# A fused attention and mixture-of-experts block: the prologue written in another order, with a shorter series for the matrix exponentials

## The chip, the cores and the metric

One Trainium2 chip, one core of it. The metric is the time of one execution in microseconds (us), measured on the device. TensorE is called PE, VectorE DVE, ScalarE ACT, GpSimd POOL and SyncE SP, as in the profile.

## The reference

The input is 16 batches of 256 tokens with 128 channels, all float32. What matters here, cut from the reference:

```python
mod = (_silu(L0_c) @ L0_wmod).reshape(16, 6, 1, -1)         # six rows of 128 per batch
sa, ca, ga, sb, cb, gb = (mod[:, i] for i in range(6))
h = _layernorm(x) * (1 + ca) + sa
x = x + ga * attention(h)          # 16 heads of 8 channels, softmax over 256 tokens, then wo
h = _layernorm(x) * (1 + cb) + sb
x = x + gb * ffn(h)

def _rotate(x, gens):              # in ffn: the six experts' output, times four matrices
    for i in range(4):
        x = x @ expm(gens[i])      # gens[i] is 128 x 128
    return x
```

`expm` is computed by scaling and squaring: each generator is divided by a power of two, the exponential of the small matrix comes from a power series, and the result is squared as often as it was halved. The attention and the feed-forward network (six experts of which each token takes two, a dense part and a gate) make up the rest.

## The kernel before

Everything is written out for five engines, each with its own list of instructions and semaphores between them. The work has two halves. The attention runs in steps, one per batch (`step(b, f, u)`, where f is the step's number; f is -4 to -1 before the first batch is complete). In step f each engine walks through 16 slots n, one per head: PE computes the scores of batch f+1 (`scores`, line 879, for the row maxima, which DVE takes at line 1310) and the transposed scores of batch f (`scores_t`, line 885, which ACT exponentiates at line 652); `pv` (line 789) multiplies with the values. At fixed slots (the table `SLOT`) stand the steps of other batches: batch f+4 is normalised (statistics on DVE, lines 1324 and 1329, the rest on POOL, lines 495 to 501), batch f+3 is turned, modulated and projected (lines 920, 657, 932, 667, 940, 676), its q and k are split in two parts (lines 348 and 350), and SP copies them into `stacks` with eight transfers (`stack_dma`, line 382). Buffers of `stacks` have to be filled with ones and zeros once, and `v_blocks` with zeros and a column of ones.

So before batch 0 can be worked on there are three steps (f = -4, -3, -2) in which the first batch and the second are normalised and projected, and step -1, which takes the maxima of batch 0 only. Before that the modulation rows are computed: `c` goes through silu, is turned, and multiplied with the whole of `wmod`; DVE takes the results in `modulations`. `keep_busy` is a run of matmuls of ones with ones whose result is not used.

The series is a Horner scheme with TAYLOR = 10: ten products (`horner`, line 839), each four matmuls of 128 x 128 (one per generator), each followed by `series` on DVE (line 1169). Four of them stand in step -1 and six in step 0 (`SERIES_AT`). Then one squaring stands in each step (`square_turn`, `turn_rot`, `square`, `take_square`): the 15 steps 0 to 14 hold squarings 1 to 15, and the 16th is in step 15 beside the first block of the feed-forward network, in bank `smax_bank[1]`. The feed-forward half follows with 8 blocks of 512 tokens.

The order on every engine is the order of the program; nothing reorders it. `need(eng, sem, v)` is a wait, `settle` is an increment that orders nothing here.

## Time and profile before

| | |
|---|---|
| median of 3 runs | 532.11 us (528.0 to 533.5) |
| the profiled execution | 530.51 us |
| its span, first to last instruction | 528.8 us |
| PE busy | 506.4 us (96%) |
| DVE busy | 432.5 us (82%) |
| ACT busy | 313.9 us (59%) |
| POOL busy | 213.4 us (40%) |
| mean granted PE clock | 0.987 of full speed |

The profile was taken in an execution of 530.51 us, so 1.7 us lie outside its span. Busy time of PE counts matmuls whose ends are modelled and which overlap, so a PE that is 96% busy is not one at its peak. The idle time of an engine that is not the one waited for costs nothing.

### The profile page before, as it was taken

What the parts mean: (1) busy time and instruction counts of PE and PEld (TensorE: products, weight loads), DVE (VectorE), ACT (ScalarE), POOL (GpSimd) and SP (SyncE); (2) the same over time, 40 slices, a digit from 0 to 9 for tenths busy, and PEclk for the clock granted to TensorE, in tenths of its full rate; (3) what the DMA queues carried; (4) which work ended last, traced back from release to release, by engine and by line L of the source; (5) the groups of instructions that cost most, each with busy time, mean ns of one, the idle gap of its engine ahead of it and who ended that gap; (6) DMA issues with size and microseconds to landing.
All of it is one profiled execution on the core that took longest, in us unless ns stands there. A gap on an engine that the chain in (4) does not pass through costs nothing.

```text
span 528.8 us, 13981 instructions
## 1 busy us (share of the span) xinstructions
PE 506.4 (96%) x4375; PEld 403.2 (76%) x4375; DVE 432.5 (82%) x1205; ACT 313.9 (59%) x647; POOL 213.4 (40%) x333
## 2 busy tenths in 40 slices
PE   8779999999999999999999989999999999999994
PEld 7667766766766767766656688999999999999993
DVE  7758788888888888888897269898989898989745
ACT  1223577777787777777885545555555555555441
POOL 7752553334434443334244033434343434434220
PEclk9989999999999999999998999999999999999998
DMA  7732033332223333332202000020102010101000
GB/s 223 255 106 75 19 94 92 89 90 79 67 65 79 91 92 92 84 88 73 63 15 62 1 1 1 1 51 2 51 0 50 0 50 0 50 0 30 1 22 20
DMA packets 33655, 30.67 MB, mean 58 GB/s; under 512 B 3223, under 2 KB 32452, under 8 KB 33492
## 3 DMA queue, kind: packets, MB, share of 16 engines
q1 hardware_dynamic: 33620, 30.23, 20.6%
q8 instruction: 19, 0.31, 0.3%
q14 instruction: 16, 0.13, 0.1%
HBM read 10.78 MB, written 2.14 MB: 24 GB/s over the span
## 4 chain that ended last, share of the span: by engine, by line
PE 88%; DVE 7%; issue 1%; DMA 1%; POOL 1%; ACT 0%; SPq 0%; DVEq 0%; POOLq 0%; ACTq 0%
PE smax L1076 17%; PE st L1050 16%; PE smax L879 16%; PE pv L789 11%; PE pv L1050 5%; PE mx L932 3%; PE pv L828 3%; PE pv L839 2%; PE st L885 2%; PE my L940 2%; DVE row_max L1310 2%; PE mx L811 1%; PE pv L822 1%; DMA w_attn<-in_w_attn 1%; PE my L797 1%
## 5 line engine op out<-in xcount | busy, mean ns | idle before, releaser
L1310 DVE TENSOR_REDUCE row_max<-smax 128x2 f32<-128x512 f32 x256 | 165.1, 684 | 30.7 <-PE smax L879 30.0
L652 ACT ACTIVATE prob<-st 128x512 f32<-128x512 f32 x256 | 140.2, 589 | 53.8 <-PE st L885 53.2
L723 ACT ACTIVATE prob<-smax,vec_cols 128x512 f32<-128x512 f32 x128 | 87.7, 685 | 93.2 <-PE smax L1076 92.0
L1076 PE MATMUL smax<-stacks 128*128 128x512 f32 x384 | 119.7, 420 | 0.0
L1050 PEld LDWEIGHTS st<-ew_rot,prob 128*128 128x128 f32 x768 | 100.0, 191 | 9.2 <-ACT prob L723 0.8
L879 PE MATMUL smax<-stacks 60*128 60x256 f32 x512 | 102.6, 311 | 4.4 <-DVE row_max L1310 2.1
L879 PEld LDWEIGHTS smax<-stacks 60*128 60x128 f32 x512 | 71.2, 185 | 44.2 <-DVE row_max L1310 21.5
L885 PE MATMUL st<-stacks 62*128 62x256 f32 x512 | 103.1, 315 | 0.8 <-ACT prob L652 0.8
L1050 PE MATMUL st<-ew_rot,prob 128*128 128x128 f32 x768 | 101.2, 275 | 0.0
L885 PEld LDWEIGHTS st<-stacks 62*128 62x128 f32 x512 | 71.6, 186 | 3.0 <-issue 1.3
L789 PE MATMUL pv<-prob,v_blocks 128*32 128x256 f32 x1024 | 70.2, 393 | 0.0
L1076 PEld LDWEIGHTS smax<-stacks 128*128 128x128 f32 x384 | 63.5, 190 | 5.9
L1379 DVE SCALAR_TENSOR_TENSOR v_blocks<-st,w_gate,v_blocks 128x128 f32<-128x128 f32 x192 | 53.8, 342 | 11.9 <-PE st L1050 11.4
L789 PEld LDWEIGHTS pv<-prob,v_blocks 128*32 128x32 f32 x1024 | 27.1, 110 | 20.6 <-issue 1.5
L462 POOL TENSOR_SCALAR ve<-mv 128x4 f32<-128x4 f32 x16 | 3.7, 230 | 90.9 <-DVE mv L1231 90.9
L547 POOL TENSOR_TENSOR wo_gated<-w_attn,gate_b 128x128 f32<-128x128 f32 x16 | 7.3, 458 | 73.1 <-PE mx L811 57.8
L1050 PEld LDWEIGHTS pv<-w_ffn,prob 128*128 128x128 f32 x256 | 33.5, 191 | 2.7
L1050 PE MATMUL pv<-w_ffn,prob 128*128 128x128 f32 x256 | 33.7, 274 | 0.0
L495 POOL TENSOR_SCALAR var_eps<-mv 128x2 f32<-128x2 f32 x17 | 3.7, 221 | 63.6 <-DVE mv L1329 63.5
L657 ACT ACTIVATE h_t<-mx,mod_t 128x256 f32<-128x256 f32 x16 | 9.0, 564 | 24.7 <-PE mx L920 24.7
L350 POOL TENSOR_TENSOR qk_parts<-qk,qk_parts 128x512 fp32r<-128x512 f32 x15 | 19.2, 1282 | 1.2
L756 PE MATMUL st<-ones 128*128 128x128 f32 x116 | 18.0, 318 | 1.2 <-POOL neg_half L434 1.2
(219 smaller groups left out, 800.5 us busy)
## 6 DMA issues: line engine op xcount, KB each, us to landing
stacks<-qk_parts SPq DMA_DIRECT2D x128, 128.0 KB, 2.4
w_ffn<-in_w_ffn SPq DMA_DIRECT2D x1, 2051.0 KB, 16.6
gate_b<-mod_dram SPq DMA_DIRECT2D x16, 128.0 KB, 2.9
mod_b<-mod_dram SPq DMA_DIRECT2D x16, 128.0 KB, 2.9
out<-prob SPq DMA_DIRECT2D x8, 256.0 KB, 2.3
stacks<-max_rows SPq DMA_DIRECT2D x64, 8.0 KB
mod_b<-mod_dram SPq DMA_DIRECT2D x16, 64.0 KB, 3.1
w_attn<-in_w_attn SPq DMA_DIRECT2D x1, 768.0 KB, 6.1
```

The lines of the kernel that those rows point to most:

```text
L350: eng.tensor_tensor(low, qk[:], high.bitcast(F32), ALU.subtract).then_inc(split_ok, 1)
L652: act.activation(prob[:, n % 8, :], st_bank[n % 2][:], ACT.Exp, scale=SCALE).then_inc(exp_done, 1)
L723: act.activation(hid[:, c % 4, :], smax_bank[c % 2][:], ACT.Gelu, bias=b1c[:, c:c + 1]).then_inc(gelu_ok, 1)
L756: pe.matmul(st_bank[0][:, 0:P], ones[:], ones[:], start=True, stop=True)
L789: last = pe.matmul(pv_bank[r][VW * j:VW * (j + 1), 0:SEQ], v_blocks[:, u, t, 8 * r + 2 * j + i, :], prob[:, (4 * g + j) % 8, SEQ * t:SEQ * ...
L828: last = pe.matmul(bank[:, P * g:P * (g + 1)], rot_t[:, g, :], rot[:, g, :], start=True, stop=True)
L879: return pe.matmul(smax_bank[n % 2][:, SEQ * t:SEQ * (t + 1)], q_stack[row:row + TERMS, un, m, P * t:P * (t + 1)], k_stack[row:row + TERMS ...
L885: return pe.matmul(st_bank[n % 2][:, SEQ * t:SEQ * (t + 1)], k_stack[row:row + TERMS + 2, u, m, P * t:P * (t + 1)], q_stack[row:row + TERM ...
L1050: last = pe.matmul(bank[:, EMB * t:EMB * (t + 1)], hid[:, c % 4, P * t:P * (t + 1)], w, start=first and t == 0, stop=final, skip_group_che ...
L1076: last = pe.matmul(smax_bank[c % 2][:], w1_parts[:, wi, P * c:P * (c + 1)], xn_parts[:, p, xi, :], start=i == 0, stop=i == 2)
L1310: dve.tensor_reduce(row_max[:, (u + 1) % 2, place(n, u + 1)[2], :], smax_bank[n % 2][:].rearrange("p (t k) -> p t k", t=TPB), AX_X, ALU.ma ...
L1379: last = dve.scalar_tensor_tensor(out=acc[:, p, t, :], in0=st_bank[e % 2][:, EMB * t:EMB * (t + 1)], scalar=w_gate[:, p, t, e:e + 1], in1= ...
```

## The change

- **Series.** SQUARINGS goes from 16 to 15, and the factor ahead of the norm in `nrm` from 2 to 1. The ten Horner products become six: the square of the scaled generator, its cube (transposed), and a chain of four products by the cube (CHAIN = 4). The five coefficient matrices of that chain (`terms`, `gen2` and `gen3_t`, which lie in `prob`) are formed on DVE by `add_first` and `add_second` and for two of them partly on POOL by `unit`. Two of the chain's products stand ahead of step -1 and two in it; none stands in step 0.
- **Prologue.** Steps -4 to -2 are gone. In their place each engine has a list in which batches 0 and 1 are normalised and projected and batch 2 normalised. The columns of the modulation that batch 0 needs are computed first (`w_shift`, from the first 5 of 12 parts of `w_attn`, a transfer of their own); the rows that only the gates and the second half need are computed at slot 13 of step -1 (`modulation_rows`, `take_rows`) and finished at slot 5 of step 0 (`finish_rows`). Batch 0 is normalised on DVE instead of POOL after the root.
- **Fills.** The first fills of `v_blocks` and of the stacks of batch 1 go from POOL and DVE to ACT (`fill`, `clear_v`); those of batches 2 and 3 stay on POOL, in steps -1 and 0 (`init_stack`), and the eight AFFINE_SELECTs on `diag` go from step 0 to step 13.
- **Transfers.** ACT issues four of the eight transfers of stack 0. `w_ffn` is split: the half with `aw2` and `ew2` is issued after stack 0, the half with the first-layer weights at the end of step 0. `x` comes in four transfers instead of three.
- **PE beside the scores.** In step -1 each score matmul of slots 0 to 12 has a second one on the other half of the array, whose result is not used (`beside`).

```diff
-SQUARINGS = 16
-TAYLOR = 10
+SQUARINGS = 15
+CHAIN = 4
...
+        terms = [prob[:, i, :].rearrange("p (g j) -> p g j", g=NG) for i in range(CHAIN + 1)]
+        gen2, gen3_t = (prob[:, CHAIN + 1 + i, :].rearrange("p (g j) -> p g j", g=NG) for i in range(2))
...
+            sp.dma_start(w_attn[:, 0:5].rearrange("p j e -> p (j e)"), a["w_attn"][:, 0:5 * EMB]).then_inc(w_attn_in, 16)
...
+            stack_rows(sp, 0, STACK_ROWS[0:2])
+            sp.dma_start(w_ffn[:, CHUNKS * P:], a["w_ffn"][:, CHUNKS * P:]).then_inc(w_ffn_in, 16)
...
+                if f == 0:
+                    sp.dma_start(w1, a["w_ffn"][:, 0:CHUNKS * P]).then_inc(w1_in, 16)
...
+            def init_stack(v):
+                pool.memset(k_stack[:, v].bitcast(F32), 1.0).then_inc(stack_init[v], 1)
+                pool.memset(q_stack[:, v].bitcast(F32), 0.0).then_inc(stack_init[v], 1)
...
+            def unit(k, i):
+
+                pool.tensor_scalar(terms[i], gen[:], 1.0 / (3 * i + 1), None, ALU.mult).then_inc(unit_steps, 1)
+                pool.wait_ge(unit_steps, k + 1)
+                pool.tensor_tensor(terms[i], terms[i], ident4[:], ALU.add).then_inc(unit_ok, 1)
...
+            x_turn(0)
+            keep_busy(3)
+            project_qk(0, w_qk[0])
...
+            project_v()
+            pe.wait_ge(gen_t_ok, 1)
+            powers(pv_bank[0], gen_t[:], gen[:])
+            keep_busy(2)
+            pe.wait_ge(gen2_ok, 1)
+            powers(pv_bank[1], gen2, gen_t[:])
+            keep_busy(2)
+            chain(0)
+            x_turn(1)
+            keep_busy(2)
+            pe.wait_ge(w_attn_rest_in, 16)
+            project_qk(1, w_qk[1])
+            chain(1)
+            pe.wait_ge(v_ok, 1)
+            project_v()
+            keep_busy(4)
...
+                        if f == -1 and n < 13:
+                            beside(n, t)
...
-                            square_turn(SQUARINGS, smax_bank[1])
                         if n == 5:
                             logits(0, smax_bank[0])
-                            square(SQUARINGS, smax_bank[1])
...
+            def take_chain(k):
+
+                i = CHAIN - 1 - k
+                dve.wait_ge(term_steps, 5 + k)
+                dve.wait_ge(series_done, 3 + k)
+                dve.scalar_tensor_tensor(out=rot[:], in0=pv_bank[k % 2][:].rearrange("p (g j) -> p g j", g=NG), scalar=chunk_ratio(i), in1=terms[i],
+                                         op0=ALU.mult, op1=ALU.add).then_inc(series_ok, 1)
```

The order of instructions changes at three places that matter below. A row is a source line, an operation, its output, its inputs and its shape; x is a count. First POOL ahead of step -1, before: `stacks` and `v_blocks` are the fills, `xhat` the normalised batch.

```order
L501 TENSOR_TENSOR xhat<-xhat,rstd 128x256
L503 MEMSET stacks 128x2048
L504 MEMSET v_blocks 128x4096
L510 MEMSET v_blocks 128x8 x16
L512 MEMSET stacks 128x2048
L495 TENSOR_SCALAR var_eps<-mv 128x2
L497 TENSOR_TENSOR rstd<-var_eps,neg_half 128x2
```

POOL at the same place in the change, where `prob` holds the coefficient matrices:

```order
L505 TENSOR_TENSOR rstd<-var_eps,neg_half 128x2
L536 TENSOR_SCALAR prob<-gen 128x512
L538 TENSOR_TENSOR prob<-prob,ident 128x512
L503 TENSOR_SCALAR var_eps<-mv 128x2
L505 TENSOR_TENSOR rstd<-var_eps,neg_half 128x2
L511 TENSOR_TENSOR xhat<-x_keep,mv 128x256
L513 TENSOR_TENSOR xhat<-xhat,rstd 128x256
L536 TENSOR_SCALAR prob<-gen 128x512
L538 TENSOR_TENSOR prob<-prob,ident 128x512
```

The fills have left this stretch of POOL, and two coefficient matrices have come in, one ahead of batch 1's normalisation and one behind it.

Second DVE between the first modulation column and the split of batch 0 (L348 and L350), before:

```order
L1141 COPY mod_t<-mx 128x32
L1143 TENSOR_SCALAR mod_t<-mod_t 128x16
L1145 COPY mod_rows<-mx 16x384
L1146 COPY mod_rows<-my 16x128
L1148 TENSOR_TENSOR bo_sum<-my,bcast 16x128
L1150 TENSOR_SCALAR mod_rows<-mod_rows 16x128
L1153 TENSOR_SCALAR mod_tmp<-mod_rows 16x256
```

DVE in the change, from the split of batch 0 to the first maximum of step -1 (L352 is the split, L1441 the statistics of a batch, L1287 and L1296 form coefficients, L1469 takes the square, L1304 a product of the chain):

```order
L352 TENSOR_TENSOR qk_parts<-qk,qk_parts 128x2x256
L1441 BN_STATS stats<-x_keep 128x6 x2
L1446 BN_AGGR mv<-stats 128x2 x2
L1287 SCALAR_TENSOR_TENSOR prob<-gen,ident 128x512
L1469 COPY prob<-pv 128x512
L1296 SCALAR_TENSOR_TENSOR prob<-prob 128x512 x3
L1441 BN_STATS stats<-x_keep 128x6 x2
L1446 BN_AGGR mv<-stats 128x2 x2
L1304 SCALAR_TENSOR_TENSOR rot<-pv,prob 128x512
L1296 SCALAR_TENSOR_TENSOR prob<-prob 128x512
L1304 SCALAR_TENSOR_TENSOR rot<-pv,prob 128x512
L1486 TENSOR_REDUCE row_max<-smax 128x2
```

The rows of the modulation have left, and the coefficient matrices and the first products of the chain now stand ahead of the first maximum.

Third PE at the start of step 0, before: after two slots (L879 and L885) comes a product of the series (L839).

```order
L839 MATMUL pv<-rot,gen_t 128x128 x4
L879 MATMUL smax<-stacks 128x256
L885 MATMUL st<-stacks 128x256
L879 MATMUL smax<-stacks 128x256
L885 MATMUL st<-stacks 128x256
L920 MATMUL mx<-ident,xhat 128x128 x2
```

PE at the start of step 0 in the change (L1006 is the scores, L1012 the transposed scores, L859 the turn of a batch):

```order
L1006 MATMUL smax0<-stacks 128x256 [waits bo_sum_ok,mod_ok,max_in0,row_max_ok,stack_in1]
L1012 MATMUL st0<-stacks 128x256
...
L1006 MATMUL smax1<-stacks 128x256 [waits row_max_ok]
L1012 MATMUL st1<-stacks 128x256
...
L859 MATMUL mx<-ident,xhat 128x128 [waits qk_ok,xhat_ok]
L859 MATMUL mx<-ident,xhat 128x128
L1006 MATMUL smax0<-stacks 128x256 [waits exp_done,row_max_ok]
```

The products have left step 0, and its first score waits for two more semaphores (`mod_ok`, `bo_sum_ok`), those of the modulation rows.

## Rows read from the trace of the kernel before

**Rows 1.** The chain that ended last, 0 to 50 us: start us, us, what

```profile
2.61 6.13 DMA w_attn<-in_w_attn
...
10.93 4.56 DVE mod_t L1143
...
15.57 2.38 DVE mod_rows L1150
...
37.03 1.09 PE pv L839 x8
...
41.59 0.59 PE pv L1007 x4
```

**Rows 2.** Busy time by stretch: prologue, step -1, step 0, step 1

```profile
0.00:28.58 28.58, 21.00 (x133) 17.89 (x133) 21.40 (x37) 5.88 (x13) 21.64 (x53) 1.00 0.74 232
28.58:49.20 20.62, 18.84 (x110) 15.15 (x111) 14.41 (x45) 4.90 (x13) 8.12 (x13) 0.92 0.24 63
49.20:69.66 20.46, 20.37 (x187) 14.86 (x187) 15.76 (x29) 11.88 (x24) 10.98 (x20) 1.00 0.23 63
69.66:84.58 14.92, 14.92 (x165) 10.27 (x164) 13.02 (x29) 11.56 (x26) 5.60 (x12) 1.00 0.31 83
```

The columns are the stretch, its length, busy us (and count) of PE, PEld, DVE, ACT and POOL, the granted clock, the DMA share and GB/s.

**Rows 3.** Instructions in order of time: start us, us, engine, line, operation

```profile
7.25 0.18 ACT L601 ACTIVATE c_t<-mx 128x16 f32<-128x16 f32 x1
...
11.95 3.51 POOL L504 MEMSET v_blocks<- 128x4096 f32 x1
...
16.16 0.56 ACT L657 ACTIVATE h_t<-mx,mod_t 128x256 f32<-128x256 f32 x1 [8.73 <-PE mx L920]
...
16.78 1.13 PE L932 MATMUL mx<-h_t,w_attn 128*128 128x256 f32 x4
...
17.94 0.84 ACT L667 ACTIVATE qk<-mx,vec_cols 128x256 f32<-128x256 f32 x2 [1.22 <-PE mx L932]
...
18.68 0.40 ACT L676 ACTIVATE v_blocks<-my 128x256 f32<-128x256 f32 x1
...
20.80 0.69 DVE L350 TENSOR_TENSOR qk_parts<-qk,qk_parts 128x512 fp32r<-128x512 f32 x1
...
20.98 1.09 POOL L497 TENSOR_TENSOR rstd<-var_eps,neg_half 128x2 f32<-128x2 f32 x1
...
21.52 2.60 SPq L382 DMA_DIRECT2D stacks<-qk_parts  x4
...
28.42 0.71 POOL L497 TENSOR_TENSOR rstd<-var_eps,neg_half 128x2 f32<-128x2 f32 x1
...
28.98 1.03 DVE L1188 TENSOR_SCALAR gen<-gen,gscale 128x128 f32<-128x128 f32 x3
...
30.56 0.61 POOL L348 CAST qk_parts<-qk 128x512 fp32r<-128x512 f32 x1
...
31.25 1.27 POOL L350 TENSOR_TENSOR qk_parts<-qk,qk_parts 128x512 fp32r<-128x512 f32 x1
...
34.91 0.60 ACT L694 ACTIVATE gen_t<-pv 128x512 f32<-128x512 f32 x1 [2.95 <-PE pv L999]
...
38.23 0.69 DVE L1169 SCALAR_TENSOR_TENSOR rot<-pv,ident 128x512 f32<-128x512 f32 x1 [0.24 <-PE pv L839]
```

**Rows 4.** Busy time and granted clock of short stretches, columns as in group 2

```profile
18.00:23.50 5.50, 3.48 (x32) 3.29 (x30) 4.75 (x12) 1.07 (x3) 2.58 (x5) 1.00 0.46 169
...
31.00:34.30 3.30, 3.30 (x21) 3.30 (x20) 0.20 (x1) 0.56 (x1) 1.45 (x2) 0.63 0.15 39
...
290.00:292.00 2.00, 2.00 (x18) 0.73 (x15) 0.00 (x0) 0.77 (x3) 0.00 (x0) 0.50 0.00 0
```

**Rows 5.** Step 15, the last squaring: instructions in order of time

```profile
280.11 0.60 PE L822 MATMUL smax<-ident,rot 128*128 128x128 f32 x4
...
284.78 1.14 PE L828 MATMUL smax<-rot,rot_t 128*128 128x128 f32 x8
```

**Rows 6.** DMA issues of the page: KB each, median us to landing

```profile
stacks<-qk_parts SPq DMA_DIRECT2D x128, 128.0 KB, 2.4
```

490 lines of the change are left out of this document (292 added, 198 removed).

## The prediction

> **What bounds the kernel now.** I read the stretches first: how long each stage lasts and how busy each engine is in it. The prologue lasts 28.58 us, step -1 20.62, step 0 20.46, and step 1, which stands for the steady loop, 14.92 with PE busy all through [rows 2]. The steps after 1 and the eight blocks of the second half run the same instructions in both kernels, except for one squaring in step 15. So the change can win or lose only in the first 69.66 us and in step 15. Step 0 does what step 1 does, less what belongs to a batch before it, and takes 5.5 us more; PE is busy 20.37 of its 20.46 us, so it is bound by PE's work and not by a wait.
>
> Then I read the chain that ended last through the first 50 us. It begins with the 6.13 us transfer of `w_attn`, then two DVE instructions on it last far longer than their size: 4.56 us for a TENSOR_SCALAR of 16 columns and 2.38 us for one on 16 partitions [rows 1]. In order of time, POOL's fill of `v_blocks` runs from 11.95 to 15.46 us and the 4.56 us instruction ends with it, at 15.49 [rows 1, 3]. So the reader is to see a DVE instruction that stood still while POOL filled, and all that needs the modulation stood behind it. Further on the chain is PE's own work: products of the series at 1.09 us each, turns of `ew2` at 0.59 [rows 1].
>
> Last I looked at the granted clock. It is 0.63 in 31.0 to 34.3 us and 0.50 in 290 to 292 us, where it is at the lower level of 1.2 GHz, and full in 18.0 to 23.5 us, where PE is busy 3.48 of 5.50 us [rows 4].
>
> **The prologue.** I walk along the new order with the durations of before. The turned `c` is ready at 7.4 us as before (7.25 + 0.18 [rows 3]). The columns of the modulation need 5/12 of the old transfer, which landed at 8.74 (2.61 + 6.13 [rows 1]), so it no longer decides. Four small matmuls and two small DVE instructions follow, about 1.1 us; no POOL fill runs then (POOL waits for the scaled generators), so no 4.56 us: columns at 8.5. ACT fills a batch's `v_blocks` first, 1024 elements a row. No row shows it; 256 elements take 0.40 and 512 take 0.60 [rows 3], so 1.0 by the slope, and two short ones make 1.5: ACT is free at 9.0 instead of 8.5, the fill costs 0.5. Modulating 0.56, projecting 1.13, bias 0.84 [rows 3], with hand-offs: q and k of batch 0 at 11.6. DVE scales the generators until 10.7 (three of the four take 1.03 [rows 3]), forms two coefficients (0.69 each, the price of `series` [rows 3]) and splits at 12.1 to 13.3. Stack 0 goes out at 0.65 a transfer on each of two queues (2.60 for four [rows 3]) and lands 2.4 us later [rows 6], at 18 us. Before, first scores began at 28.58.
>
> But the stack does not decide, the series does. PE reaches step -1 only after it has issued the square, the cube, two chain products, and batch 1's turn and projection. One link after the other from 13.3: statistics of batch 1 and a coefficient on DVE, 1.6; copy of the square, 0.7; cube on PE 1.09; its copy on ACT 0.60; meanwhile three coefficients, 2.1; chain product 1.09, turn 0.5; modulating 0.56; projection 1.13; chain product 1.09; values 0.6 and four `keep_busy`, 1.0. With hand-offs of about 0.1 us that ends at 23.3 us. This counts no contention between DVE and POOL, and this is the unknown of the walk. DVE's coefficients (0.69) read SBUF twice, and POOL runs at the same time two `unit` pairs (0.61 by the CAST, 1.27 by the TENSOR_TENSOR of the same size [rows 3]) and two normalisations. What the rows say: POOL's root took 1.09 us where it began inside DVE's 0.69 us split, and 0.71 elsewhere [rows 3]; so it lost 0.38, about the 0.51 that was left of the split (20.80 + 0.69 - 20.98). If such a pair always waits for the other, the same walk has DVE wait 0.6 and 1.3 behind the first `unit`, and some 0.6 to 1.3 more behind the second, partly off the path: it ends at 25.2. The bounds are 23.3 and 25.2. I take 25.0, near the upper one, because both long waits in the trace [rows 1] and the stretched root look like whole waits. The prologue gives 28.6 - 25.0 = **3.6 us**. The price of ACT's own DMA issues is bounded by 2.6 (as on SP) and by nothing; ACT is not waited for until the cube's copy, at about 18.
>
> The Trainium skill, SBUF — State Buffer, section "SBUF: two separate sides", says that DVE and GpSimd share a pair of ports as an exclusive lock held for the whole instruction, and that a DVE instruction with two SBUF inputs takes it against a GpSimd one that reads SBUF. By that rule the walk ends at the upper bound, without it at the lower; the trace agrees with a lock in its 4.56 us row, and the difference would be 1.9 us of the total.
>
> **Step -1.** It now has 16 heads with a second matmul beside most of them, two products instead of four, no first turn of the generators, the same three turns of `ew2` and projection, and three small matmuls for the modulation rows. PE's work before was 18.84 us in 20.62 [rows 2], of which the stretch at clock 0.63 wasted over 1 us and some 1.7 were `keep_busy`. Taking off two products (2.2) and the first turns (0.6), and adding 1 for the rows of the modulation and 1.5 for the matmuls beside (bounded by nothing, when both run together, and by their own length), PE has 15.5. DVE had 14.41 us [rows 2]; two products' takings less (1.4), the scaling gone (1.7), a coefficient (0.7) and the copies (0.6) more make 12.6 to 14. Neither is at its bound because each head hands over twice, so 17.0; bounds 16 and 18.5. That gives 20.6 - 17.0 = **3.6 us**. Transfers do not decide here: POOL splits batch 1 at about 27, SP needs 5.2 for eight transfers and 2.4 to land [rows 3, 6], so stack 1 is there at 35 and wanted at 42.
>
> **Step 0.** Six products leave it: 6 x 1.09 = 6.5 us of PE [rows 1, 2] and 6 x 0.69 = 4.1 of DVE [rows 3]. PE is left with 20.37 - 6.5 = 13.9, DVE with 15.76 - 4.1 = 11.7 plus 1.8 for `finish_rows`, 13.5. The next limit is then neither alone but the head-by-head hand-over, and I take the length of step 1, 14.9 [rows 2]; bounds 14.0 and 17. Gain 20.5 - 14.9 = **5.5 us**. `finish_rows` has three TENSOR_SCALARs, and POOL's `init_stack(3)` (two fills) runs at about the same time, the pair of the 4.56 us row. I cost that at nothing since POOL begins its fills behind batch 4's normalisation, just after; if they coincide, it costs up to 3.6.
>
> **Step 15.** The last squaring goes: turn 0.60, products 1.14 [rows 5], which stood in PE's way: **1.5 us** (bounds 0.5 and 1.8). The eight AFFINE_SELECTs moved to POOL in step 13, `w_ffn`'s second transfer in step 0 and the later `x` cost nothing by my count: POOL is busy 5.60 of 14.92 us in a step [rows 2], and the transfers fit between the stacks.
>
> **Sum.** 3.6 + 3.6 + 5.5 + 1.5 = 14.2 us. The profiled execution of before took 530.51, so the changed kernel takes 516.3. The median of the runs shown is 532.11 and they reach from 528.0 to 533.5, so the profiled one is 1.6 below the median; I stay with 516.3. About 1% (5.3 us) is what a measurement of this kernel can tell from no change.
>
> **The rivals.**
> 1. *The clock falls in the new prologue.* Between the values of batch 0 (12.1 us) and the cube (17) PE has one product and two `keep_busy`; before, every gap was filled with 28 of them. For it: the clock fell at 31 us after PE had been thin. Against: at 18.0 to 23.5 PE was busy 63% of the time and kept full clock [rows 4]. At the lower level about 3 us of PE's path take twice as long: +3 us, 519.3.
> 2. *No lock, and the low clock of 290 us [rows 4] goes.* That is 1.9 from the lower bound, or up to 3 us from step 15, whose PE work changes: 512.8.
> 3. *A transfer or a fill takes the place of the products in steps 0 and 1*: `init_stack(3)` ahead of `finish_rows` (up to 3.6), or the 1 MB of first-layer weights ahead of the maxima of step 1 on SP's queue. Stacks of the same size take 5.2 us to issue, and the maxima are wanted some 7 us into the step: +4 us, 520.3.
> 4. *The first scores begin no earlier* because the longer list ahead of them takes what the fills gave; then only the other terms remain: 530.5 - 10.6 = 519.9.
> 5. *Slower:* the clock stays low through steps -1 and 0, where DVE is now the slower partner and PE waits each head. Then PE's 15.5 and 13.9 us take 31 and 27.8 at half rate [rows 4]: +14.0 and +12.9 against my 17.0 and 14.9, and 3 in the prologue: 516.3 + 29.9 = 546.2. It decides from about 17 us of PE work at the lower level behind the prologue's 3, when the whole gain of 14.2 is spent and the kernel falls behind. Against it: in 49.20 to 69.66 the clock was full, and `beside` keeps PE at work in step -1.
>
> **How the numbers follow.** My forecast, between 513.5 and 519, has 0.45. Rival 1 has 0.25, rival 2 0.12, rival 3 0.10, rival 4 0.05, rival 5 0.03. The range from 511.5 to 522 holds the forecast and rivals 1 to 4 with nearly all of their spread, and the bounds of the lock, of step -1 and most of step 0. All but rival 5 are faster by over 1%; partial forms of it, and rivals 1 and 3 and a slow step 0 together, leave some for no change: faster 0.93, same 0.04, slower 0.03.
>
> **What would show it.** Right: the first score at 24 to 26 us; step 0's first transposed score at 41 to 43; step 1's at 56 to 58; step 15 shorter by 1.5; the rest alike to 0.5 us. A first score at 23.3 says no lock. PE waiting for `row_max` in step 0 says that DVE bounds it. A granted clock under 0.9 in 13 to 25 us is rival 1, a DMA as releaser of a score in steps 0 or 1 is rival 3. I am wrong altogether if the steady steps change length, because something in them depends on how the early steps leave the queues.

## The result, and the profile after

| | before | changed |
|---|---|---|
| median, 20 runs each | 530.54 us (526.17 to 533.61) | 525.36 us (519.61 to 535.61) |
| ratio | | 0.9878, interval 0.9847 to 0.9909 |
| the profiled execution | 530.51 us | 530.13 us |
| its span | 528.8 us | 528.4 us |
| mean granted PE clock in it | 0.987 | 0.973 |

The kernel is faster by 1.2%, some 6 us, where the forecast was 14 and its range ended at 522. Some executions run at a lower granted clock and take over 1.5% longer than the fastest of their kernel; ratios and intervals leave them out (here six of the changed kernel's 20, the profiled one among them) and medians count them. So the first trace, 4.8 us above the median, shows more loss than a usual run has, and a second trace of the same kernel is read beside it (experiment 13, 522.71 us).

First the stretches, as in [rows 2], with the same columns: prologue, step -1, step 0, step 1 of the changed kernel, first trace.

```profile
0.00:26.35 26.35, 21.42 (x108) 18.28 (x108) 18.30 (x56) 12.36 (x25) 17.28 (x32) 0.94 0.58 161
26.35:44.48 18.13, 14.62 (x105) 10.06 (x105) 14.42 (x26) 7.49 (x19) 10.44 (x17) 1.00 0.31 78
44.48:66.87 22.39, 17.41 (x138) 11.43 (x139) 16.53 (x28) 11.68 (x24) 9.85 (x15) 0.77 0.51 115
66.87:83.17 16.30, 14.90 (x163) 10.18 (x162) 12.93 (x29) 11.55 (x26) 5.52 (x12) 1.00 0.45 135
```

Step 0 has six products less and lasts 22.39 us instead of 20.46. PE's work in it fell to 17.41 us, but it is no longer what sets the length: PE is idle for 5 us, and the granted clock of the stretch is 0.77 instead of full. Step 1, whose instructions are those of before, lasts 16.30 instead of 14.92.

The instructions of the changed kernel at these places, in order of time (start us, us, engine, line, operation; in brackets the idle time ahead of it and what ended it):

```profile
44.48 0.35 PE L1006 MATMUL smax<-stacks 60*128 60x256 f32 x1 [1.85 <-DVE bo_sum L1267]
...
50.96 0.61 POOL L513 TENSOR_TENSOR xhat<-xhat,rstd 128x256 f32<-128x256 f32 x1
51.23 3.91 DVE L1272 TENSOR_SCALAR mod_rows<-mod_rows 16x128 f32<-16x128 f32 x1
51.52 1.81 POOL L523 MEMSET stacks<- 128x2048 f32 x1
53.26 1.81 POOL L524 MEMSET stacks<- 128x2048 f32 x1
...
57.51 0.58 PE L1006 MATMUL smax<-stacks 60*128 60x256 f32 x1 [4.64 <-DVE row_max L1486]
...
69.77 0.60 SPq L418 DMA_DIRECT2D w_ffn<-in_w_ffn  x1
70.61 1.14 SPq L392 DMA_DIRECT2D stacks<-max_rows  x2
```

A TENSOR_SCALAR of 16 partitions, the first of `finish_rows`, takes 3.91 us: it begins inside the last instruction of POOL's normalisation (L513), behind which POOL's two fills of stack 3 follow without a gap, and it ends with them. It is the 4.56 us row of [rows 1] once more, in another place. Behind it stand the maxima, and PE waits 4.64 us. In step 1 the maxima of batch 1 are issued behind the 1 MB of first-layer weights. The chain that ended last passes through both (start us, us, what):

```profile
51.31 3.83 DVE mod_rows L1272
...
71.21 4.30 DMA stacks<-max_rows
```

In the second trace the same stall took another of these instructions (L1276) and lasted for one of the two fills (48.16 to 49.96 us), and the chain passes through one more transfer: the last part of `x`, which SP issues behind the first maxima of step -1 and for which DVE waits ahead of `finish_rows`.

```profile
46.13 1.29 DVE L1486 TENSOR_REDUCE row_max<-smax 128x2 f32<-128x512 f32 x2 [0.97 <-DMA x_keep<-in_x]
...
47.77 2.32 DVE L1276 TENSOR_SCALAR mod_tmp<-mod_tmp 16x256 f32<-16x256 f32 x1
```

```profile
37.70 8.39 DMA x_keep<-in_x
```

The prologue of the changed kernel, first trace, in order of time:

```profile
5.77 2.07 PE L845 MATMUL pv<-gen_abs,ones 128*128 128x512 f32 x2 [0.99 <-ACT gen_abs L635]
...
11.95 1.71 DVE L1287 SCALAR_TENSOR_TENSOR prob<-gen,ident 128x512 f32<-128x512 f32 x2
...
12.01 2.01 POOL L536 TENSOR_SCALAR prob<-gen 128x512 f32<-128x512 f32 x1 [5.63 <-DVE gen L1323]
14.10 1.31 POOL L538 TENSOR_TENSOR prob<-prob,ident 128x512 f32<-128x512 f32 x1
...
14.33 1.63 DVE L352 TENSOR_TENSOR qk_parts<-qk,qk_parts 128x512 fp32r<-128x512 f32 x1
```

DVE's second split instruction, 0.69 us in [rows 3], takes 1.63 here and ends some 0.5 us behind POOL's L538, inside which it began. The first line matters as much: the sums of the generators take 2.07 us here and 1.13 in other traces of the same instruction (below).

Last the granted clock of four stretches of the first trace, in the columns of [rows 2]:

```profile
19.00:23.00 4.00, 3.94 (x20) 3.53 (x18) 2.90 (x7) 2.16 (x4) 3.75 (x4) 0.57 1.16 206
47.00:49.00 2.00, 2.00 (x7) 1.28 (x5) 1.33 (x5) 0.80 (x3) 0.00 (x0) 0.50 1.13 255
57.00:63.00 6.00, 5.49 (x37) 3.46 (x37) 3.63 (x6) 2.80 (x6) 3.38 (x6) 0.50 0.10 29
292.00:298.00 6.00, 6.00 (x34) 4.15 (x33) 0.80 (x3) 2.17 (x4) 0.37 (x1) 0.52 0.00 0
```

The first three were not there before; each follows an idle of PE: 2 us ahead of the cube, 1.85 us ahead of step 0, 4.64 us in its middle. There PE is at the lower level, 1.2 GHz. The last one is that of [rows 4], and it is still there.

**The ledger** of the two traces of the changed kernel, against the profiled execution of before. Positive is time lost against the forecast. Steps 4, 13 and 15 are read from the turns of the maxima, the matmul on `max_tiles` that stands twice in each step.

| | forecast | first trace, 530.13 us | second trace, 522.71 us |
|---|---|---|---|
| first score at | 25.0 | 26.35 (+1.35) | 23.29 (-1.7) |
| step -1 | 17.0 | 18.13 (+1.1) | 17.70 (+0.7) |
| step 0 | 14.9 | 22.39 (+7.5) | 19.60 (+4.7) |
| step 1 | 14.9 | 16.30 (+1.4) | 17.27 (+2.4) |
| step 4 | as before | +0.2 | +0.2 |
| step 13 | as before | +1.1 | +0.6 |
| step 15 and what follows | 1.5 less | 0.4 less (+1.1) | 1.9 less (-0.4) |
| sum | | +13.8 | +6.5, of 6.4 |

Step 0 is the largest loss in both, and steps 0 and 1 together lose 8.9 us in the first and 7.1 in the second.

### The profile page after: what moved, and what is told of

It reads as the page before. It is cut to its first block, busy times and chain, and to the rows that moved or that the text cites. A ratio compares the mean times of both kernels' runs of the same rounds, so it can differ in the third digit from the quotient of the medians.

```text
span 528.4 us, 13817 instructions
## 1 busy us (share of the span) xinstructions
PE 499.8 (95%) x4285; PEld 394.8 (75%) x4285; DVE 426.3 (81%) x1205; ACT 322.3 (61%) x663; POOL 215.4 (41%) x318
## 4 chain that ended last, share of the span: by engine, by line
PE 85%; DVE 8%; issue 2%; SPq 2%; DMA 1%; ACT 1%; DVEq 0%; ACTq 0%
PE smax L1189 17%; PE st L1163 16%; PE smax L1006 15%; PE pv L927 11%; PE pv L1163 5%; DVE row_max L1486 3%; PE mx L865 3%; PE pv L966 2%; PE st L1012 2%; PE mx L949 1%; PE my L870 1%; PE pv L960 1%; PE my L935 1%; PE my L978 1%; SPq L365 1%
## 5 line engine op out<-in xcount | busy, mean ns | idle before, releaser
L1006 PE MATMUL smax<-stacks 60*128 60x256 f32 x512 | 103.5, 315 | 12.6 <-DVE row_max L1486 8.6
L1006 PEld LDWEIGHTS smax<-stacks 60*128 60x128 f32 x512 | 72.5, 188 | 52.9 <-DVE row_max L1486 30.2
L1012 PE MATMUL st<-stacks 62*128 62x256 f32 x512 | 104.1, 318 | 0.3 <-ACT prob L751 0.2
L1012 PEld LDWEIGHTS st<-stacks 62*128 62x128 f32 x512 | 73.0, 190 | 2.2 <-issue 1.2
L927 PE MATMUL pv<-prob,v_blocks 128*32 128x256 f32 x1024 | 71.3, 397 | 0.0
L352 POOL TENSOR_TENSOR qk_parts<-qk,qk_parts 128x512 fp32r<-128x512 f32 x15 | 19.2, 1278 | 1.2
L865 PE MATMUL mx<-h_t,w_attn 128*128 128x256 f32 x64 | 19.2, 425 | 0.1
L1373 DVE SCALAR_TENSOR_TENSOR nb<-mv,rs 128x4 f32<-128x4 f32 x16 | 16.4, 1027 | 2.2 <-POOL rs L481 2.2
```

The costliest lines, as they stand in the source:

```text
L352: eng.tensor_tensor(low, qk[:], high.bitcast(F32), ALU.subtract).then_inc(split_ok, 1)
L865: last = pe.matmul(mx[:, SEQ * i:SEQ * (i + 1)], w, h_t[:], start=True, stop=True)
L927: last = pe.matmul(pv_bank[r][VW * j:VW * (j + 1), 0:SEQ], v_blocks[:, u, t, 8 * r + 2 * j + i, :], prob[:, (4 * g + j) % 8, SEQ * t:SEQ * ...
L1006: return pe.matmul(smax_bank[n % 2][:, SEQ * t:SEQ * (t + 1)], q_stack[row:row + TERMS, un, m, P * t:P * (t + 1)], k_stack[row:row + TERMS ...
L1012: return pe.matmul(st_bank[n % 2][:, SEQ * t:SEQ * (t + 1)], k_stack[row:row + TERMS + 2, u, m, P * t:P * (t + 1)], q_stack[row:row + TERM ...
L1373: dve.scalar_tensor_tensor(out=nb2[:, k], in0=mv2[:, k, :, 0], scalar=-1.0, in1=rs2[:, k], op0=ALU.mult, op1=ALU.mult).then_inc(shift_ok, 1)
```

## The experiments

Runs 1 to 4 were made together, 5 to 8, 9 to 12 and 13 to 15 too. The kernel before had a median of 529.24, 533.22, 527.94 and 529.60 us beside them, so times are best compared within a group, and ratios across.

**1. The fill ahead of the normalisation in step 0.**

```diff
+                if f == 0:
+                    init_stack(3)
                 if 0 <= f and 0 <= f + 4 < BATCH + (f == 1):
                     normalise_x(b + 4)
-                if f == 0:
-                    init_stack(3)
```

> The changed kernel with one pair of POOL blocks swapped in step 0: the two fills of stack 3 ahead of batch 4's normalisation instead of behind it, so that they end before DVE reaches the modulation rows at slot 5. Theory A (the fills hold DVE's TENSOR_SCALAR for 3.9 us, PE runs dry for 4.6 us and then works at the lower clock for 6.8 us): the 3.91 us row falls to under 0.5 us, PE's idle 4.64 us and the low clock at 57 to 64 us go, step 1 starts about 6 us earlier, and the time is 5 to 7 us below the changed kernel's 525.4, so 518 to 520 (ratio to before 0.978 to 0.982). Rival B (what step 0 lost lies in PE's clock, which falls whatever DVE does): the row falls but the time gains under 3 us. Rival C (the slack is eaten later, by the transfers of step 1 and of step 13): step 0 shortens by 5, the end by under 2.

521.62 us (519.21 to 525.29), ratio 0.9873 (0.9828 to 0.9918). In its trace:

```profile
41.54 5.16 SPq L365 DMA_DIRECT2D stacks<-qk_parts  x8
46.75 1.14 SPq L392 DMA_DIRECT2D stacks<-max_rows  x2
...
47.57 0.37 DVE L1272 TENSOR_SCALAR mod_rows<-mod_rows 16x128 f32<-16x128 f32 x1
```

3.91 us became 0.37, so what held the row is shown. From one turn of the maxima in step 0 to the next it took 11.46 us; with the fills in their old place it took 14.82, 14.67, 15.01 and 14.49 in the traces of the changed kernel and of 2, 9 and 14, where the rows waited for both fills, and 12.45 in that of 13, where one waited for a single fill. So the stall costs 1.0 to 3.5 us there. Theory A wanted 5 to 7 us of the whole and a clock that stays up: it missed both. The ratio is that of the changed kernel (0.9878, and 0.9913 in 13) within its interval, and the clock was 0.63 and 0.52 in 52 to 56 us. The next limit stands close behind: SP issues the second maxima of batch 0 only behind the eight transfers of stack 2.

**2. The first-layer weights in the prologue; 3. both.**

```diff
             sp.dma_start(x_keep[:, 8:12, :], ...)
+            sp.dma_start(w1, a["w_ffn"][:, 0:CHUNKS * P]).then_inc(w1_in, 16)
...
-                if f == 0:
-                    sp.dma_start(w1, a["w_ffn"][:, 0:CHUNKS * P]).then_inc(w1_in, 16)
```

> The changed kernel with the 1 MB transfer of the first-layer weights issued in the prologue, behind the x transfer that follows stack 0, instead of at the end of step 0. Theory A (it stands ahead of the row maxima of step 1, PE waits 1.4 us for them): the wait for stacks<-max_rows at 75.7 us goes, and the time falls by 1.3 to 2 us, ratio to before about 0.984. Rival B (the maxima are late because SP still has the eight stack transfers to issue, not because of this transfer): they land no earlier than 1 us less, time within 0.7 us of the changed kernel. Rival C: stack 1, behind it now, lands later than step 0 wants it (44.5 us), slower by what is missing.

> Both edits together. If the two are separate losses they add up: 6.5 to 9 us below the changed kernel, 516 to 519, near the 516.3 of the prediction, ratio to before 0.973 to 0.979. If the later slack is bounded by SP's issues in step 1 and step 13 (rival C of the first run), it is no better than the first run by more than 0.5 us.

The early weights: 524.13 us (516.88 to 525.89), ratio 0.9823 (0.9766 to 0.988). Both: 519.88 us (517.34 to 524.86), ratio 0.9839 (0.9792 to 0.9887). The two turns of the maxima in step 1 are 8.2 to 10.2 us apart in the five traces with the late weights (8.54 and 9.50 in those of the changed kernel) and 7.07 to 7.09 with the early ones, 7.07 in before; so the queue place cost 1.1 to 3.1 us. The totals tell less: the three ratios overlap, and both edits together are no better by theirs than the second alone, so it is not shown here that the two add up in the time.

**4. The kernel before with 15 squarings.**

```diff
-SQUARINGS = 16
+SQUARINGS = 15
...
-                            square_turn(SQUARINGS, smax_bank[1])
-                            square(SQUARINGS, smax_bank[1])
```

(with the other lines of the last squaring, and the factor ahead of the norm 1 instead of 2; the series keeps its ten products)

> The kernel before with 15 squarings instead of 16 and the norm's factor 1 instead of 2, everything else as before: the last squaring of step 15 goes. The prediction's term says 1.5 us faster (529.0 against 530.5, ratio 0.997). Rival (the clock of step 15 decides: with less work PE idles more there and the low clock, which took 6.8 us before, comes earlier or twice, as in the changed kernel's 3.4 and 6.8 us): no gain or up to 2 us slower. If only the clock row moves and the time of the undisturbed stretch falls by 1.5, both are true.

525.99 us (524.28 to 530.06), ratio 0.9961 (0.9931 to 0.9991): about 2 us, with an interval from 0.5 to 3.7. The traces give the term by itself. From the same `pv` to the same transposed scores of step 15, at full clock in both, it took 7.23 us before (first two rows) and 5.33 here (last two): 1.9 us.

```profile
278.62 1.07 PE L789 MATMUL pv<-prob,v_blocks 128*32 128x256 f32 x16
...
285.85 1.06 PE L885 MATMUL st<-stacks 62*128 62x256 f32 x4
```

```profile
277.36 1.07 PE L787 MATMUL pv<-prob,v_blocks 128*32 128x256 f32 x16
...
282.69 0.73 PE L883 MATMUL st<-stacks 62*128 62x256 f32 x4
```

In the profiled run the rest behind the last turn of the maxima takes 243.0 us instead of 247.5, since the low clock of [rows 4] was absent too:

```profile
290.00:296.00 6.00, 6.00 (x58) 4.39 (x50) 1.92 (x6) 3.74 (x7) 1.15 (x2) 1.00 0.01 3
```

In the 15 traces of the changed kernel and its variants the same rest takes 242.8 to 243.1 us in eight, 244.4 to 246.1 in five, 247.5 in the first and 251.4 in one. So low clock behind the last squaring, which costs 0 to 8 us, differs from execution to execution.

**5 to 8**, each on the kernel of 3. That kernel was not timed again beside them, and the kernel before was 4 us slower here than beside 3, so the totals of 5, 6 and 8 show no gain over 3; they lie within 1 us of each other.

5, the modulation rows taken at head 13 (`(f, n) == (-1, 13)` instead of `(-1, 15)`).

> The base is the kernel of the run with the fill first and the weights early (519.88 us). One edit: DVE takes the three modulation rows at head 13 of step -1, right behind PE's matmuls for them, and no longer behind its last maximum at head 15. Theory A (step 0 begins late because its first score waits 1.85 us for bo_sum, and the time is on the path): the start of step 0 goes from 43.42 to about 41.7 us, the wait is under 0.5 us, and the later starts come 1.0 to 1.8 us earlier; 518.4. Rival B (the wait only covered the next limit, the eight stack transfers that SP issues from 43.89 us and behind which the maxima of batch 0 stand): step 0 begins at 41.7, but its ninth head begins when it did, near 52, and the later steps move by under 0.4 us; 519.9.

519.36 us (517.03 to 521.91). The start of step 0 came from 43.42 to 42.22 and the wait from 1.85 to 0.66, but in the middle of the step PE began at 53.81 instead of 54.10, and the later turns came 0.55 us earlier. That is near rival B's "under 0.4" and far from theory A. Whether SP's queue took it, as B says, is not shown: here DVE waits 2.12 us for the last part of `x` ahead of `finish_rows`, a limit that neither theory had.

6, POOL's order in step -1.

```diff
+                if f == -1:
+                    init_stack(2)
+                    normalise_x(3)
                 if 0 <= f + 1 < BATCH:
                     split_max(b + 1, (u + 1) % BUFS, 0)
-                if f == -1:
-                    init_stack(2)
-                    normalise_x(3)
```

> Same base (519.88 us). One edit: in step -1 POOL fills the stacks of batch 2 and normalises batch 3 ahead of the split of the first maxima, in the 5 us in which it had nothing to do; so batch 2 is split, and its stack issued by SP, about 2 us earlier than 43.89. Theory B (the second half of step 0 waits for the second maxima, which SP issues at 49.33, 2.8 us after they are ready at 46.5, behind eight stack transfers): the maxima are issued at about 47.3, the idle of PE ahead of head 8 of step 0 shrinks by 1.5 to 2, and the later steps come that much earlier; 518. Theory A' (the second half of step 0 is late because finish_rows keeps DVE for 2.4 us and the clock is low there): under 0.5 us; 519.6. The split of the first maxima may come 0.9 us later, which would show at the turn at 37.5.

518.52 us (516.62 to 520.58). The stack was issued at 40.72 instead of 43.89, but its eight transfers took 7.43 us instead of 5.39, and the maxima went out at 48.19 instead of 49.33. The later turns came 1.5 us earlier, 1.2 of it behind the first score. Theory B (1.5 to 2) points the right way with a smaller size.

7, POOL's two `unit` pairs as one instruction each on DVE, and the AFFINE_SELECTs of step 13 all behind the maxima.

```diff
-            unit(0, 1)
             normalise_x(1)
-            unit(1, 0)
```

(DVE gets `add_unit(1)` behind `add_first(3)` and `add_unit(0)` behind `add_second(1)`)

> Same base (519.88 us). Two edits in stretches far apart. (1) The two coefficients that POOL forms with two instructions each are formed on DVE with one each. Theory L (DVE's work in the prologue is stretched by POOL's instructions beside it: 1.71 for two of 0.69, 1.40 for the cast of 0.4, 2.73 for three of 0.68, 1.56 for one): those rows fall to 1.38, 0.4, 2.05 and 0.68, and the first score comes 0.7 to 1.5 us earlier than 25.72. Rival: the added 1.38 us of DVE work eats it, first score within 0.3 us. (2) The first four AFFINE_SELECTs of step 13 move behind the split of the maxima, to the other four. If they slow the stack transfers that SP issues at the same time (5.92 for eight against 5.12), these take 5.12 again and the wait of 1.48 us ahead of head 8 of step 13 falls to about 0.7; if not, it stays. Together 518.3 if both, 519.9 if neither.

515.73 us (513.74 to 518.23), ratio 0.9702 (0.966 to 0.9745), 2.8 to 3.6 us below the others of its group and more than the 1.6 expected. DVE in its prologue:

```profile
10.10 1.29 DVE L1283 SCALAR_TENSOR_TENSOR prob<-gen,ident 128x512 f32<-128x512 f32 x2
...
11.91 0.42 DVE L350 CAST qk_parts<-qk 128x512 fp32r<-128x512 f32 x1
12.37 0.69 DVE L352 TENSOR_TENSOR qk_parts<-qk,qk_parts 128x512 fp32r<-128x512 f32 x1
...
15.06 2.73 DVE L1297 SCALAR_TENSOR_TENSOR prob<-prob 128x512 f32<-128x512 f32 x3
```

The rows beside the first pair fell to their own length, that beside the normalisation did not. The first score came at 22.31 us, 1.0 us earlier than with the pairs on POOL and the same short sums (23.35 in 1); what else of the 3 us is the edit's and what the clock's (0.994 in the profiled run) is open. The second edit did nothing for the transfers: with the selects moved, the eight transfers took 6.22 us, and in run 8, where they stood in their old place, 5.10.

```profile
233.97 6.22 SPq L365 DMA_DIRECT2D stacks<-qk_parts  x8
...
246.21 5.52 POOL L529 TENSOR_SCALAR_AFFINE_SELECT diag<-diag 32x512 f32<-32x512 f32 x8
```

8, `keep_busy(9)` instead of `keep_busy(2)` behind the square.

> Same base (519.88 us). One edit: 14 more matmuls of ones behind the square in the prologue, which fill most of PE's idle 2.04 us there; they end before the cube can start. If idle PE time in the prologue is what lets the clock fall in steps -1 and 0 (it was 0.50 in a stretch of step -1 or step 0 in four of four kernels with the new prologue), the granted clock in 30 to 55 us is higher and the time falls by 1 to 2 us; 518.5. If the clock depends on what follows instead, the same low stretches stay at steps -1 and 0: within 0.5 us, 519.9.

518.9 us (516.68 to 526.85). The idle ahead of the cube went from 2.04 to 0.46 us, and the clock in 44 to 48 us was 0.57 as without it (0.58). Filling this gap does not spare the low clock of step 0.

**9 to 12.** 9 is the changed kernel with one edit; 10 has the edits of 1, 2, 5, 6 and 9 and the first of 7, 11 adds one to 10, and 12 adds one to 11.

```diff
             pe.transpose(st_bank[1][:, 32:32 + NVEC], vec_rows[:], ident[0:NVEC, 0:NVEC])
+            keep_busy(2)
```

> The changed kernel with one edit: four matmuls of ones behind the turn of the vector rows, which fill PE's idle 0.99 us ahead of the sums of the generators. In five of the eight traces of the new prologue PE ran at half rate from there to about 13 us (2.07 us for these sums, first score at 25.6 to 26.4), in three not (1.13, first score at 22.3 to 25.4); before had matmuls there. Theory S (the idle 1 us is what keeps the clock at its lower level at the start): the sums take 1.13 here and the first score of the profiled execution comes at 23.4 to 24.4, the median falls by 1 to 2 us against 525.36: 523.8. Rival: which level PE starts with does not depend on the gap; in a single trace it may show 2.07 again, and the median stays at 525.4. No step behind the prologue changes.

526.75 us (523.35 to 529.43), ratio 0.9953 (0.9907 to 0.9999), where 523.8 was expected. The sums took the short time, but then the cube ran at half rate:

```profile
5.53 1.12 PE L846 MATMUL pv<-gen_abs,ones 128*128 128x512 f32 x2
...
15.94 2.07 PE L881 MATMUL pv<-gen_t,prob 128*128 128x128 f32 x8 [2.86 <-DVE prob L1470]
```

and the clock was 0.61 in 18 to 23 us, the first score at 25.20. The time did not fall: theory S is not borne out as a cure.

> Together: fill first, first-layer weights early, modulation rows taken at head 13, POOL's work of step -1 ahead of the split, units on DVE, and the four matmuls at the start. Expected from the parts (519.9 with the first two; then 1.2 at the start of step 0, 1 to 1.5 for the earlier stack of batch 2, 1.0 for the units, 1 to 2 for the start): about 515. If the rows and the earlier stack share one limit (the maxima of batch 0 behind eight transfers on SP), the head 8 of step 0 begins at the same distance from the first score as with the earlier stack alone, and the sum is 516.5.

517.33 us (513.75 to 519.65), ratio 0.9774 (0.9732 to 0.9816), above the 515 of the sum and the 516.5 of a shared limit, and above the 515.73 of 7 alone. PE still waited 2.81 us in the middle of step 0, and DVE 2.04 us for the last part of `x`.

11, SP's order in step 0.

```diff
                     max_dma(b, u, 1)
                     if f == 0:
+                        stack_rows(sp, 2, STACK_ROWS)
...
-                    stack_rows(sp, (u + 3) % BUFS, STACK_ROWS)
+                    if f >= 0:
+                        stack_rows(sp, (u + 3) % BUFS, STACK_ROWS)
```

> As the last, and on SP the second maxima of batch 0 stand ahead of the eight transfers of stack 2 instead of behind them. Theory B (that queue place is what PE waits for ahead of head 8 of step 0, 2.2 to 2.7 us): the maxima are issued within 0.3 us of being ready, the wait falls under 0.7 us, the time by 1.5 to 2: 513.3. Rival C (DVE's finish_rows, or the low clock there, is the next limit): the wait names DVE or another releaser and falls by under 1 us: 514.5. Price: stack 2 is issued some 5 us later, and it is needed at the first score of step 1; if PE waits for it there, that is on the row and takes back up to 2 us.

515.3 us (514.41 to 517.12), ratio 0.9742 (0.9706 to 0.9779). The wait ahead of head 8 of step 0 is gone, and none appears for stack 2 at step 1; the 2.0 us between the medians agree with theory B, though the two intervals overlap. One wait of 1.63 us is left in the step, at 45.05 us, behind a DVE that waits 1.73 us for the last part of `x`:

```profile
45.05 0.38 PE L1006 MATMUL smax<-stacks 60*128 60x256 f32 x1 [1.63 <-DVE row_max L1493]
```

12, in step -1, heads 13 to 15, four matmuls of ones each (`pe.matmul(my[:, 0:P], ones[:], ones[:], ...)`).

> As the last, and PE runs 12 matmuls of ones beside heads 13 to 15 of step -1, where it idled 0.7 to 1.9 us in every trace and behind which the granted clock was 0.5 to 0.58 in 44 to 48 us in every one of them. If that idle is what the clock falls for, the stretch shows 0.8 or more and the kernel is 1 to 2 us faster: 512. If PE's thin heads ahead of it matter or the fall is only moved, the low stretch comes elsewhere and the time is the same or, by the added 1.3 us of PE work, up to 1 us longer.

517.73 us (513.51 to 518.89), ratio 0.9776 (0.9734 to 0.9819). Two stretches, first of 11, then of 12:

```profile
44.00:48.00 4.00, 2.86 (x24) 1.19 (x24) 3.51 (x9) 1.49 (x3) 1.47 (x3) 0.75 0.58 149
48.00:52.00 4.00, 3.86 (x41) 2.64 (x41) 2.97 (x6) 2.54 (x5) 1.39 (x4) 0.82 0.46 127
```

```profile
44.00:48.00 4.00, 3.80 (x39) 2.34 (x38) 3.64 (x11) 3.68 (x9) 3.23 (x5) 1.00 0.28 74
48.00:52.00 4.00, 2.27 (x30) 1.21 (x28) 3.48 (x7) 1.31 (x4) 0.42 (x2) 1.00 0.77 204
```

The clock stayed full in this trace, the only one of the new prologue without a low stretch in steps -1 to 1. But the 12 matmuls stood on the path and put step 0's first turn of the maxima 2.5 us later, and the median is 2.4 us above that of 11. One trace does not show that the matmuls kept the clock up.

**13 to 15, for the size of the shares.** 13 is the changed kernel again, 14 has the edit of 7 alone (the coefficients, not the selects), 15 those of 1, 2 and 11.

> The changed kernel, nothing edited, as the base of the other two. 525.4 us, ratio to before 0.988. In its trace PE may run at half rate from 5.7 to 13 us (first score near 26) or not (near 23.4), since both were seen with this prologue.

> The changed kernel with one edit: both coefficients that POOL formed are formed on DVE. If the contention of DVE and POOL costs what the traces say (first score 23.35 with them on POOL and 22.31 without, both with the sums of the generators at 1.13 us), the median falls by 1.0 us, and by up to 3 if the shorter idle of PE ahead of the cube also spares the low clock that two of four such traces had at 18 to 23 us. Rival: the stalls behind it take it up, since the maxima stand behind SP's queue whatever the prologue does: under 0.5 us.

> The changed kernel with the three edits against waits in steps 0 and 1: POOL's fill of stack 3 ahead of the normalisation, the first-layer weights in the prologue, and on SP the second maxima of batch 0 ahead of stack 2. By the starts of the later steps in the traces they give 3.4, 1.6 and about 1.5 to 2 us: 6.5 to 7 us together, 518.7, ratio to before 0.975. If the time is instead the low clock's, which these edits leave alone, 523 or more.

| | median | ratio |
|---|---|---|
| 13, the changed kernel | 525.24 us (521.63 to 535.64) | 0.9913 (0.9873 to 0.9952) |
| 14, coefficients on DVE | 525.86 us (520.16 to 533.01) | 0.9879 (0.9834 to 0.9924) |
| 15, the three stalls out | 516.47 us (515.67 to 519.05) | 0.9748 (0.97 to 0.9796) |

The three edits are worth 8.8 us, more than the 6.5 to 7 expected. Coefficients on DVE alone are not told from nothing: the median is 0.6 us higher, the ratio 0.0034 (1.8 us) lower, and the intervals overlap, so neither the 1.0 us nor the rival's 0.5 is settled. The stretches of 13 and then of 15, as above:

```profile
0.00:23.29 23.29, 17.08 (x109) 14.56 (x110) 19.00 (x56) 12.25 (x25) 16.23 (x30) 1.00 0.63 171
23.29:40.99 17.70, 14.63 (x105) 10.04 (x105) 13.75 (x26) 7.48 (x19) 11.97 (x19) 1.00 0.37 96
40.99:60.59 19.60, 16.37 (x138) 10.61 (x138) 14.92 (x28) 11.40 (x24) 10.07 (x15) 0.83 0.58 123
60.59:77.86 17.27, 14.92 (x164) 10.19 (x164) 12.94 (x29) 11.55 (x26) 5.51 (x12) 1.00 0.45 135
```

```profile
0.00:25.56 25.56, 20.54 (x108) 17.24 (x108) 18.89 (x56) 12.36 (x25) 16.18 (x30) 1.00 0.57 156
25.56:43.26 17.70, 14.63 (x105) 10.05 (x105) 13.73 (x26) 7.49 (x19) 11.97 (x19) 1.00 0.52 156
43.26:60.69 17.43, 17.23 (x140) 11.52 (x140) 12.81 (x28) 11.32 (x24) 9.93 (x15) 0.71 0.51 138
60.69:75.52 14.83, 14.83 (x164) 10.18 (x164) 12.93 (x29) 11.55 (x26) 5.53 (x12) 1.00 0.32 88
```

In 15 PE is busy through step 0 and step 1 has its 14.8 us again. From the first score to the start of step 2 it takes 49.96 us, and 13 takes 54.57: 4.6 us of the 8.8 are seen here, in a trace in which 15 had the lower clock in step 0 (0.71). The rest goes with the clock of the whole execution: the runs of 13 had 0.959 to 0.988, those of 15 0.982 to 0.994. Runs at 0.988 or 0.989 took 521.6 and 523.6 us (13) and 515.8, 516.4 and 518.6 (15), some 5.7 us apart. By these few runs about two thirds of the 8.8 is the waiting itself; the last third goes with a clock that is low more often where PE waits. That the waits cause it is likely from the order of the two in the traces, and not shown by an experiment of its own. How the 8.8 divides among the three edits is not shown either.

## Why the prediction was wrong, step by step

**Step 0** is the step that failed: 14.9 us forecast, 22.39 in the first trace and 19.60 in the second. The prediction was right that the products leave PE with 14 us of work, and took the length of step 1 for the rest. But it costed `finish_rows` against `init_stack(3)` "at nothing since POOL begins its fills behind batch 4's normalisation, just after". POOL's order was read, and the moment at which DVE's instructions start was not compared with it. In the first trace DVE's row began at 51.2 us, inside that normalisation, POOL filled from 51.5, and both ran to 55.1. In the second a row waited for one fill. A wait that ends with the other engine's instruction was already in [rows 1], and that one too began inside an earlier POOL instruction, the fill of `stacks` from 10.20 to 12.00 us, and lasted through the next. Two fills of 1.81 us are 3.6 us, the prediction's own upper bound.

The Trainium skill, SBUF — State Buffer, section "SBUF: two separate sides", says that the holder of the shared port pair keeps it for a whole instruction while the other fully blocks. The 3.91 us row and its 0.37 in experiment 1 agree with that. How many POOL instructions a row waits for differs between executions: of the five traces with the fills in their old place, DVE got in between the two fills in those of 2 and 13 and behind both in the other three. What decides it is open.

Without the stalls step 0 is still longer than forecast: in the trace of 15 it lasts 17.43 us, with PE busy 17.23 of them at a granted clock of 0.71. The prediction took full clock for it outside rivals 1 and 5, and 14 of the 15 new traces have a low stretch in steps -1 or 0.

**SP's queue** is the second step that failed. The prediction named the 1 MB of weights as a rival with 0.10, jointly with the fill, and priced the two as alternatives at +4 us. They are in two steps, so both losses stand in each trace of the changed kernel. A third, from the eight transfers of stack 2 ahead of the second maxima of step 0, it did not see, though it had written down their 5.2 us and that maxima are wanted some 7 us into a step. In before these eight were issued from 46.86 to 51.96 us, beginning 2.3 us ahead of step 0, and the maxima were ready at 53.84, when the queue was free. In the first trace of the change they begin at 44.95, 0.5 us behind the start of the step, because POOL splits batch 2 only behind two fills and a normalisation in step -1, and the maxima go out at 50.62, 3.6 us behind their turn on PE (47.02). The three edits against the fill and these two queue places took 8.8 us off (15). A fourth, "the later `x`", was costed at nothing too: its last part is issued at 37.70 us in the second trace, takes 8.39 us, and DVE waits for it. In no run was this transfer moved, so its price is not shown.

With the three stalls out the kernel takes 516.47 us, where the forecast for the change was 516.3. That they agree is in part luck: in the trace of 15 step 0 is 2.5 us over its forecast and step 13 is 1.9 us longer than before, while the low clock that before had behind the last squaring is absent.

**The prologue.** 3.6 us forecast, 2.2 in the first trace and 5.3 in the second, which has the same kernel. The walk was longer than the chip at full clock: with the `unit` pairs on POOL the first score came at 23.3 us (experiment 13, and 23.35 in 1), without them at 22.3 (7) and 22.1 (11). So the contention of these pairs costs 1.0 to 1.2 us, against the 1.9 between the bounds, and both bounds stood 1.0 to 1.9 too high. The links that the walk lists add up to 23.3 without any hand-off, so its hand-offs are not in that sum, and it is too long even so. The sign "a first score at 23.3 says no lock" misleads for the same reason: the score came at 23.29 and 23.35 with DVE's rows stretched beside POOL's. What made 26.35 of it in the first trace was the clock, rival 1, which had 0.25 and was priced at +3: 3.1 us. In the second trace, of the same kernel, it did not come. It fell where the prediction did not look as well: PE idles 0.99 us ahead of the sums of the generators, and ran at half rate from there (2.07 us) until it had projected batch 0.

**Step -1.** 17.0 forecast, 18.13 and 17.70 measured, inside the bounds. 1.85 us of it is a wait that the prediction had only as "three small matmuls": `take_rows` behind the last maximum. Taking it earlier gave 1.2 us at that place, and little at the end (5).

**Step 15** was forecast at 1.5 us and is 1.9 by itself in the trace (4), just over its upper bound of 1.8. Costed at nothing were the selects, for whose place no price was found (7), and two transfers that were not free: the weights' cost 1.1 to 3.1 us in step 1, and DVE waits for that of `x`. **Rival 5**, slower, did not come: the clock was low for parts of step 0 (0.77 on average), never through it. **Rivals 2 and 4** did not come either, though the low clock of step 15 is absent in eight of the 15 traces. The last sign, that steady steps keep their length, held but for steps 4 (0.2 us) and 13 (0.6 to 1.1 us in the two traces).

The chances of faster and the sign were right; the range was too narrow, because it took one rival at a time. That rivals 1 and 3 and a slow step 0 could come together was written down as a case for "same", and not carried into the range.

## What to carry to other kernels

When work leaves a step, list what was hidden under it, queue by queue: for each transfer that PE waits for, what stands ahead of it on its queue and how long that takes to issue, against the new length. Costs of this sort add up over steps, so a range has to hold their sum. Of two instructions that have blocked each other once in the trace, compare the start times in the new order, and do not argue from which comes first on its own engine. Look for each wait that the new program adds, as the one on the last part of `x` here. And move the fills or transfers before counting the gain: three edits of a few lines made some 1% into 2.5%.

## What the runs showed of the hardware

- **The first matmuls' rate differs between executions of one kernel.** The sums of the generators took 2.07 or 2.08 us in seven of the 15 traces with the new prologue and 1.12 or 1.13 in seven (1.80 in one). Of these, the four with matmuls of ones ahead of the sums (9 to 12) took 1.12, 1.80, 1.12 and 1.13, and of the eleven without seven took the long time; that is too few to say that the filler helps. The two traces of the changed kernel differ by 3.1 us in their first score, of which the low stretch at 19 to 23 us is a part. The granted clock in the profile reads 1.00 for 6 to 8 us in both kinds, so here the durations tell the level and the clock row does not. The Trainium skill, TensorE: Matmul & The Clock Gate, section "What's actually happening", says that the low rate is the resting state and that activity releases it, and that this is not timed from the kernel's start; the two kinds of trace of one kernel agree with that (2.07 in the first trace of the changed kernel, 1.13 in experiment 13).
- **A low stretch between 40 and 65 us** stands in 14 of the 15 traces of the changed kernel and its variants (before had one at 31 us [rows 4]); only in experiment 12, with PE kept busy at the end of step -1, the clock was full throughout. An idle stretch alone does not decide: after 2.86 us ahead of the cube the clock was 0.61 in 18 to 23 us in experiment 9, and 1.00 in experiment 13 after 2.85 us. What tells the cases apart is open.
- **Eight transfers of a stack take 5.1 to 5.2 us to issue, and in two to four places of a run 5.3 to 7.4.** In step 12 SP issues a stack, the four `mod_b` and the maxima back to back, and there it shows. Of the changed kernel, first trace:

```profile
244.81 5.96 SPq L365 DMA_DIRECT2D stacks<-qk_parts  x8
250.97 1.88 SPq L422 DMA_DIRECT2D mod_b<-mod_dram  x4
252.90 1.15 SPq L392 DMA_DIRECT2D stacks<-max_rows  x2
...
255.70 0.35 PE L1006 MATMUL smax<-stacks 60*128 60x256 f32 x1 [1.87 <-DVE row_max L1486]
```

  From one turn of the maxima to the next it took 8.38 us there, 7.24 in before and in experiments 8 and 12, where these eight took 5.10 to 5.12 us, and up to 9.77 us in the others (14). The selects are not the cause (7, 8); what is stays open.
